# A graph layer on one core: reciprocal root by GpSimd's power, cosines compared in PSUM, counts masked straight from PSUM

### Which function is being tuned?

```python
h = relu(layernorm(x))                      # x: (64, 128, 1024); statistics over the last axis
x_avg = h.mean over the batch               # one vector of 128 for each of 1024 nodes
x_norm = x_avg / max(norm(x_avg), 1e-12)
sim = (x_norm @ x_norm.T + 1.0) * 0.5       # 1024 x 1024
adj = (sim + gumbel0 > 1.0 - sim + gumbel1)
adj_sym = clip(adj + adj.T, 0, 1)
nmask = clip(adj_sym + eye, 0, 1)
common = nmask @ nmask.T
W = adj * where(adj_sym * (common > 1) > 0, common / common.max() * common, 0)
deg = W.sum(axis=0); dinv = where(deg > 0, deg ** -0.5, 0)
Wn = dinv[:, None] * W * dinv[None, :]
out = x + (Wn applied over the nodes to h @ weight) + bias
```

### Which lines change?

GpSimd makes the reciprocal root with one power (exponent -0.5) and two small operations in place of six, and ScalarE's Sqrt and VectorE's reciprocal ahead of it go. The difference of the two gumbel planes is made by VectorE beforehand (seven of eight blocks ahead of the batch sum), every block having a buffer, and the cosine block in PSUM is compared with it directly. The copies of counts to fp16 go to ScalarE, VectorE masks the counts straight from PSUM into fp16, with three row buffers in PSUM in place of two, and ScalarE squares the masked counts. The degrees come from products of the masked counts with themselves, whose diagonals VectorE takes out and reduces. The splits for the first plain pairs move to ScalarE (high parts) and into the loop of the comparisons (low parts). GpSimd keeps its two additions a unit and does nothing after the first pass.

```diff
-        gum = [goutf[:, 0:2 * N], goutf[:, 2 * N:4 * N], nm_f[:, 2 * N:4 * N], xring_f[:, 0:2 * N],
-               xring_f[:, 2 * N:4 * N], nm_f[:, 0:2 * N]]
-        sim_h = [region_a[:, s, :] for s in (0, 1)]
-        one_m = [region_a[:, s, :] for s in (2, 3)]
-        score0 = [region_a[:, s, :] for s in (4, 5)]
-        score1 = [region_a[:, s, :] for s in (6, 7)]
+        region_f = region_a[:, :, :].rearrange("p a n -> p (a n)")
+        gum = ([goutf[:, 0:2 * N], goutf[:, 2 * N:4 * N], nm_f[:, 2 * N:4 * N], xring_f[:, 0:2 * N],
+                xring_f[:, 2 * N:4 * N]] + [region_f[:, 2 * N * s:2 * N * (s + 1)] for s in range(3)])
+        less = [g[:, 0:N] for g in gum]
...
+        gram_ps = xwp[0]
+        row_ps = big + [xwp[1]]
...
-            sp.wait_ge(xsum_made, 2)
-            sp.wait_ge(xw_done, CACHED)
-            load_gumbel(5)
-            for i in range(G_RING, NB):
-                sp.wait_ge(adj_made, sim_upto(i - G_RING))
+            for i in range(5, NB):
+                for s in range(8 + 2 * (i - 5), 10 + 2 * (i - 5)):
+                    sp.wait_ge(h_made, 4 * GROUPS - 15 + s)
                 load_gumbel(i)
...
-            def newton(q, y_ready, count, signal, base):
-
-                pool.wait_ge(y_ready, count)
-                y, v, t = y0[:, q, :], ve4[:, q, :], nt[:, q, :]
+            def spread(q, count, signal, base):
+
+                pool.wait_ge(ve_made, count)
                 r, m = rn[:, q, 0, :], rn[:, q, 1, :]
-                nc.gpsimd.tensor_tensor(t, y, y, ALU.mult).then_inc(pool_step, 1)
+                nc.gpsimd.tensor_tensor(r, ve4[:, q, :], minus_half[:, :], ALU.pow).then_inc(pool_step, 1)
                 pool.wait_ge(pool_step, base + 1)
-                nc.gpsimd.tensor_tensor(t, t, v, ALU.mult).then_inc(pool_step, 1)
+                nc.gpsimd.tensor_tensor(m, mv[:, q, :, 0], r, ALU.mult).then_inc(pool_step, 1)
                 pool.wait_ge(pool_step, base + 2)
-                nc.gpsimd.tensor_tensor(t, threes[:, :], t, ALU.subtract).then_inc(pool_step, 1)
-                pool.wait_ge(pool_step, base + 3)
-                nc.gpsimd.tensor_tensor(r, y, t, ALU.mult).then_inc(pool_step, 1)
-                pool.wait_ge(pool_step, base + 4)
-                nc.gpsimd.tensor_tensor(m, mv[:, q, :, 0], r, ALU.mult).then_inc(pool_step, 1)
-                pool.wait_ge(pool_step, base + 5)
                 nc.gpsimd.tensor_tensor(m, zeros[:, :], m, ALU.subtract).then_inc(signal, 1)
...
-            for p, (i, c0, c1) in enumerate(SIM_PIECES):
-                pool.wait_ge(onem_made, p + 1)
-                pool.wait_ge(g_loaded[i % G_RING], 16 * (i // G_RING + 1))
-                if i >= 2:
-                    pool.wait_ge(adj_made, sim_upto(i - 2))
-                nc.gpsimd.tensor_tensor(score1[i % 2][:, c0:c1], one_m[i % 2][:, c0:c1],
-                                        gum[i % G_RING][:, 2 * c0 + 1:2 * c1:2], ALU.add).then_inc(score1_made, 1)
-
-            for i in range(NB - 1):
-                pool.wait_ge(ahi_made, i + 1)
-                nc.gpsimd.tensor_tensor(a_lo[:, i, :], a_m[:, i, :], a_hi[:, i, :],
-                                        ALU.subtract).then_inc(alo_pool, 1)
...
             act.wait_ge(xw_kept, 4)
-            act.wait_ge(a_lo_made, 6)
-            for e in range(2):
-                nc.scalar.activation(op_plain(1, e, 0), kept_xw(2 + e), ACT.Copy).then_inc(a_hi_made, 5 if e else 1)
-
-
-            for p, (i, c0, c1) in enumerate(SIM_PIECES):
-                act.wait_ge(sim_done, p + 1)
-                if i >= 2:
-                    act.wait_ge(score0_made, sim_upto(i - 2))
-                nc.scalar.activation(sim_h[i % 2][:, c0:c1], big[i % 2][:, c0:c1], ACT.Copy, scale=0.5,
-                                     bias=0.5).then_inc(simh_made, 1)
-                act.wait_ge(simh_made, p + 1)
-                if i >= 2:
-                    act.wait_ge(score1_made, sim_upto(i - 2))
-                nc.scalar.activation(one_m[i % 2][:, c0:c1], sim_h[i % 2][:, c0:c1], ACT.Copy, scale=-1.0,
-                                     bias=1.0).then_inc(onem_made, 1)
+            for p in range(2):
+                if p:
+                    act.wait_ge(a_lo_made, 6)
+                for e in range(2):
+                    nc.scalar.activation(op_plain(p, e, 0), kept_xw(2 * p + e), ACT.Copy).then_inc(a_hi_made, 5 if e else 1)
 
 
             for i in range(0, NB, 2):
                 act.wait_ge(sym_done, i + 1)
                 nc.scalar.activation(nm_m[:, i, :], sym_ps[i], ACT.Sign).then_inc(nm_even, 1)
 
-            def high_a(p):
-                i, c0, c1 = PIECES[p]
-                act.wait_ge(a_made, p + 1)
-                nc.scalar.activation(a_hi[:, i, c0:c1], a_m[:, i, c0:c1], ACT.Copy).then_inc(ahi_made, 1)
-
-
-            for p, (i, c0, c1) in enumerate(PIECES):
-                act.wait_ge(common_done, p + 1)
-                act.wait_ge(c16_made, min(i + 1, NB - 1))
-                nc.scalar.activation(a_m[:, i, c0:c1], big[i % 2][:, c0:c1], ACT.Square,
-                                     scale=C_DOWN).then_inc(sq_common, 1)
-                if p >= NB:
-                    high_a(p - 1)
-                    continue
+
+            for i in range(NB + 1):
+                if i < NB - 1:
+                    act.wait_ge(upper_done, i + 1)
+                    nc.scalar.activation(c16[:, i, (i + 1) * P:N], row_ps[i % 3][:, (i + 1) * P:N],
+                                         ACT.Copy).then_inc(c16_made, 1)
                 if i >= 1:
-                    high_a(i - 1)
-            high_a(len(PIECES) - 1)
-
-            act.wait_ge(deg_done, 1)
-            nc.scalar.activation(col_s[:, :], deg_ps, ACT.Sqrt).then_inc(degs_made, 1)
+                    act.wait_ge(m_made, i)
+                    nc.scalar.activation(a_m[:, i - 1, :], m16[:, i - 1, :], ACT.Square).then_inc(a_made, 1)
+
+            act.wait_ge(deg_made, 2)
+            nc.scalar.activation(col_s[:, :], deg[:, :], ACT.Sqrt).then_inc(degs_made, 1)
...
-                    if not (first and u == 1):
-                        keep_rn(g - 2, u % 2)
-                    dve.wait_ge(sd_made, g + 1)
-                    nc.vector.reciprocal(y0[:, u % 2, :], sd[:, u % 2, :]).then_inc(y0_made, 1)
                     if more:
                         for k in range(1, 4):
                             tile_moments(*nxt, k)
+                    keep_rn(g - 1, (u + 1) % 2)
...
+            def make_less(i):
+
+                dve.wait_ge(g_loaded[i], 16)
+                nc.vector.tensor_tensor(less[i], gum[i][:, 1:2 * N:2], gum[i][:, 0:2 * N:2],
+                                        ALU.subtract).then_inc(less_made, 1)
+
+            for i in range(NB - 1):
+                make_less(i)
 
             dve.wait_ge(h_used, 2 * GROUPS)
             dve.wait_ge(pool_added, 2 * GROUPS + 1)
             for h in range(2):
                 nc.vector.tensor_tensor(halves(x_sum)[h], halves(sum_ps)[h], halves(pool_sum)[h],
                                         ALU.add).then_inc(xsum_made, 1)
+            make_less(NB - 1)
...
-            def make_score0(p):
-                i, c0, c1 = SIM_PIECES[p]
-                dve.wait_ge(simh_made, p + 1)
-                dve.wait_ge(g_loaded[i % G_RING], 16 * (i // G_RING + 1))
-                if i >= 2:
-                    dve.wait_ge(adj_made, sim_upto(i - 2))
-                nc.vector.tensor_tensor(score0[i % 2][:, c0:c1], sim_h[i % 2][:, c0:c1],
-                                        gum[i % G_RING][:, 2 * c0:2 * c1:2], ALU.add).then_inc(score0_made, 1)
-
-            make_score0(0)
+            def low_plain(p, e):
+
+                dve.wait_ge(a_hi_made, 6 * p + (6 if e else 1))
+                nc.vector.tensor_tensor(op_plain(p, e, 1), kept_xw(2 * p + e), op_plain(p, e, 0),
+                                        ALU.subtract).then_inc(a_lo_made, 5 if e else 1)
+
             for p, (i, c0, c1) in enumerate(SIM_PIECES):
-                if p + 1 < len(SIM_PIECES):
-                    make_score0(p + 1)
-                dve.wait_ge(score1_made, p + 1)
-                dve.wait_ge(score0_made, p + 1)
-                nc.vector.tensor_tensor(adj_m[:, i, c0:c1], score0[i % 2][:, c0:c1], score1[i % 2][:, c0:c1],
+                dve.wait_ge(sim_done, p + 1)
+                dve.wait_ge(less_made, i + 1)
+                nc.vector.tensor_tensor(adj_m[:, i, c0:c1], big[i % 2][:, c0:c1], less[i][:, c0:c1],
                                         ALU.is_gt).then_inc(adj_made, 1)
+                if 3 <= p <= 6:
+                    low_plain((p - 3) // 2, (p - 3) % 2)
 
 
             for i in range(1, NB, 2):
                 dve.wait_ge(sym_done, i + 1)
                 nc.vector.tensor_scalar(nm_m[:, i, :], sym_ps[i], 1.0, None, ALU.min).then_inc(nm_odd, 1)
 
-            def low_a(p):
-
-                i, c0, c1 = PIECES[p]
-                dve.wait_ge(ahi_made, p + 1)
```

(215 more changed lines are left out.)

12 lines of the change are left out of this document (removed).

### What does the profiler show before the change?

How to read it: one execution, slowest core, us unless ns; L and a number is a source line. 1 busy time by engine, 2 the same in 40 slices (tenths; PEclk the granted TensorE clock), 3 DMA queues, 4 the chain that set the end, 5 groups by cost and what they waited for, 6 DMA issues and landing times.

```text
span 892.5 us, 13744 instructions
## 1 busy us (share of the span) xinstructions
PE 808.2 (91%) x4734; PEld 420.6 (47%) x4734; DVE 665.6 (75%) x995; ACT 473.4 (53%) x533; POOL 140.4 (16%) x157
## 2 busy tenths in 40 slices
PE   1878776583999999999999999999999999999998
PEld 0434342343444455555555555555555555555553
DVE  7999979888997667666666677677677676666763
ACT  3778846244443655555555555555555555555550
POOL 3889837434000000000000000000000000000000
PEclk9988989695899999999999999999999999999999
DMA  9999812201043232222222222323322222222112
GB/s 355 407 322 329 332 48 94 95 1 48 0 142 139 105 121 109 95 94 94 94 94 94 94 94 97 115 107 115 122 102 94 94 94 94 94 94 95 48 60 82
DMA packets 29115, 109.48 MB, mean 123 GB/s; under 512 B 3360, under 2 KB 3488, under 8 KB 28064
## 3 DMA queue, kind: packets, MB, share of 16 engines
q1 hardware_dynamic: 29088, 109.13, 32.6%
HBM read 75.56 MB, written 33.55 MB: 122 GB/s over the span
## 4 chain that ended last, share of the span: by engine, by line
PE 76%; DVE 9%; POOL 7%; issue 5%; ACT 2%; DMA 1%; POOLq 0%; SPq 0%; DVEq 0%; ACTq 0%
PE psum L1198 60%; PE psum L1189 8%; PE psum L1217 5%; POOL tt L408 5%; DVE tt L787 2%; DVE region_a L823 2%; PE psum L1156 1%; DVE stats L634 1%; DVE stats L635 1%; DVE region_a L820 1%; ACT tt L439 1%; DMA xring<-in_x_dram 1%; DVE region_a L778 1%; PE psum L1178 0%; PE psum L1084 0%
## 5 line engine op out<-in xcount | busy, mean ns | idle before, releaser
L1198 PE MATMUL psum<-tt,aop 128*128 128x512 f16 x1260 | 279.1, 379 | 0.5 <-DVE gout L930 0.5
L1198 PE MATMUL psum<-tt,region_a 128*128 128x512 f16 x1260 | 279.1, 379 | 0.4 <-DVE gout L930 0.4
L1198 PEld LDWEIGHTS psum<-tt,aop 128*128 128x128 f16 x1260 | 122.1, 98 | 142.8 <-issue 1.0
L1198 PEld LDWEIGHTS psum<-tt,region_a 128*128 128x128 f16 x1260 | 122.0, 98 | 142.7 <-issue 0.9
L939 DVE SCALAR_TENSOR_TENSOR gout<-psum,w_back,gout 128x512 f32<-128x512 f32 x90 | 67.4, 749 | 64.8 <-PE psum L1198 64.8
L930 DVE SCALAR_TENSOR_TENSOR gout<-psum,w_back,xring 128x512 f32<-128x512 f32 x120 | 89.4, 746 | 23.9 <-PE psum L1198 22.7
L602 ACT ACTIVATE s<-psum 128x512 f32<-128x512 f32 x28 | 16.7, 597 | 152.9 <-PE psum L1189 152.9
L947 DVE TENSOR_TENSOR region_a<-region_a 128x1024 f16<-128x1024 f32 x56 | 68.6, 1225 | 33.0 <-ACT region_a L593 33.0
L1043 PE MATMUL psum<-tt,ident 128*128 128x512 f32 x128 | 68.9, 690 | 25.8 <-ACT tt L439 25.8
L1189 PEld LDWEIGHTS psum<-w,region_a 128*128 128x128 f16 x1344 | 79.7, 98 | 13.4 <-issue 0.5
L1189 PE MATMUL psum<-w,region_a 128*128 128x128 f16 x1344 | 84.2, 219 | 0.0
(11 more groups left out here) (150 smaller groups left out, 807.0 us busy)
## 6 DMA issues: line engine op xcount, KB each, us to landing
xring<-in_x_dram SPq DMA_DIRECT2D x96, 512.0 KB, 4.7
out_dram<-gout SPq DMA_DIRECT2D x64, 512.0 KB, 2.6
region_a<-in_x_dram SPq DMA_DIRECT2D x32, 512.0 KB, 6.4
gout<-in_L_gnn_gumbel_dram SPq DMA_DIRECT2D x4, 1024.0 KB, 6.4
tt<-in_L_gnn_gumbel_dram SPq DMA_DIRECT2D x2, 1024.0 KB, 8.2
xring<-in_L_gnn_gumbel_dram SPq DMA_DIRECT2D x2, 1024.0 KB, 12.0
gout<-in_adj_dram SPq DMA_DIRECT2D x1, 64.0 KB, 4.9
bias_c<-in_L_gnn_bias_dram SPq DMA_DIRECT2D x1, 0.5 KB, 16.0
```

Of the source, the lines that this page charges most:

```text
L1198: mm = nc.tensor.matmul(bank, a[:, j * P:(j + 1) * P], tt[:, t, part, j, :], start=(opens and j == 0 and a is hi and part == 0), stop=(j = ...
```

### How fast was the old version?

| | |
|---|---|
| time, median of 3 (range) | 895.45 us (894.08 to 896.74) |
| profiled execution, its time and span | 894.29 us, span 892.5 us |
| busy share TensorE / VectorE / ScalarE / GpSimd | 91% / 75% / 53% / 16% |
| first pass, to the last of GpSimd's additions | 8 to 121.5 us |
| sum and norms | 121.5 to 137.3 us |
| cosines and comparison | 137.3 to 168.5 us |
| rest of the symmetric adjacency | 168.5 to 178.6 us |
| counts, mask, degrees | 178.6 to 216.9 us |
| weights scaled and split, second pass | 216.9 to 892.5 us |

### What did the forecast say?

TensorE sets the unchanged second pass, so only its earlier start counts: 1 + 4 - 10.5 - 8 = -13.5 us, with 2 us more allowed for a looser first pass, gives 880 us, range 868 to 889 us.

### Did it help?

The edit saved 2.6% of the run time.

The changed kernel takes 871.58 us (median of 4, 870.29 to 872.70) against 895.19 us for the kernel before: a ratio of 0.9735, 95% interval 0.9712 to 0.9757, or 23.6 us less. The forecast was 880 us with a range of 868 to 889 us.

A forecast was written before the change was run, and what follows sets the result against it.

The forecast's parts named there:

- 2 us of allowance: Taken off the sum of -13.5 us for a first pass that loosens somewhat, giving 880 us.
- First pass: Unit of 6.55 us filled by GpSimd; about nothing expected from the changed operations, plus 1 us.
- the 0.9 us given to the power and the two operations behind it: First pass, GpSimd's small operations in the 6.5 us loop 0.9 + 4.8 + 0.1 + 0.7.
- End of the first pass: Seven differences of 1.2 us take turns with three GpSimd additions of 2.36 us; batch sum starts about 4 us later.
- Cosines: Cosine stage, VectorE busy 30.4 of 31.2 us before; some 16 us of VectorE and 20 us of TensorE after, gain 10.5 us.
- TensorE's term: TensorE's time after the change: about 20 us in the cosines with adjacency work between, 26 us with waits in the counts.
- The price of a comparison: Cosine stage: a VectorE comparison without GpSimd beside it takes about 1.2 us a row, against 3.23 us.
- Counts and degrees: From 38.3 us before: masking 1.6 us a row, TensorE sets 26 us, diagonals 2.5 us, scaling 2 us; gain about 8 us.
- Taking out the diagonals: Counts and degrees: VectorE's work on the diagonals adds some 2.5 us on the path to the scaling.
- Second pass: The part behind the change, its length set by TensorE; should keep its length and only start earlier.
- The feared case: GpSimd's power costs over 2 us in all 16 units' loops: about 30 us added, 15 us gained, 910 us; slower 0.05.

### Why was the prediction right in its direction and short in its size?

The forecast was 880 us, within 868 to 889 us, from 1 us and 4 us lost in and behind the first pass, 10.5 us gained in the cosines, 8 us gained in the counts, and 2 us of allowance. The kernel took 871.6 us. The stages below are measured on the two profiled executions.

**Main cause of the gain.** GpSimd and VectorE were taking turns at SBUF. In the kernel before, VectorE's scores, comparisons and maskings had both inputs in SBUF, and GpSimd's additions ran beside them. With GpSimd's work in those two stages cut to four columns and every VectorE instruction left as it was, the old kernel falls from 895.2 to 869.5 us, about as much as the whole change brings (871.6 us); its comparisons fall from 3.23 to 1.22 us. The change gets rid of the turns by leaving GpSimd nothing behind the first pass. It also takes one input from PSUM: with 18 GpSimd additions put beside the comparisons and maskings of the changed kernel they stay at 1.2 us, and the time rises by 4.6 us only. The Trainium skill, "SBUF — State Buffer", section "Who interferes with whom", has this as a rule: an instruction of VectorE with two SBUF inputs contends with a GpSimd instruction that reads SBUF, and one with at most one SBUF input outside the two-port modes doesn't. The traces agree: 0.29 to 0.85 us for the diagonal blocks (two inputs in SBUF), no change at 1.2 us for those with one in PSUM.

**First pass: forecast +1 us, less 2 us of allowance; measured +4.7 us.** The forecast had a unit (four batch entries) keep its 6.5 us: GpSimd does three small operations fewer, but VectorE's copy of eight numbers a partition and the variance now stand between GpSimd's second addition and its next power. The mechanism was right and a size was off. The copy does wait until GpSimd's second addition ends (copy 87.14 us, addition 87.11 us), and the variance and the next power do stand behind it. The missed term is the 0.9 us given to the power and the two operations behind it: the power takes 1.02 us and the three together 1.5 us with their gaps (80.77 to 82.31 us), so that the unit is 7.0 us and not 6.5 us. From the second unit to the last, 14 units take 98.2 us in place of 91.8 us; the second unit starts 1.6 us earlier, which leaves 4.7 us. With the copy moved forward alone the unit falls to 6.44 us and the kernel to 865.8 us. The power in place of four small operations and two hops over other engines is thus worth about 0.1 us a unit (6.54 to 6.44 us), and the copy's new place cost 0.55 us. The allowance of 2 us for a pass that loosens had no row behind it, and went the wrong way.

**End of the first pass: forecast +4 us; measured +4.4 us.** Right. The forecast had seven differences of two SBUF inputs take turns with GpSimd's last three additions, ahead of the batch sum. With the differences moved behind the sum, the sum starts 9.0 us behind GpSimd's last small operation instead of 14.5 us.

**Norms: not in the sum; measured +2.7 us, open.** The same 48 products took 11.3 instead of 8.6 us, at a mean granted TensorE clock of 0.54 instead of 0.80, 1.2 GHz for most of the stage. TensorE stood idle for 7.0 us just ahead of them, 2.7 us before the change. With the differences moved behind the sum it was idle for 1.5 us, and the norms took 10.4 us at 0.67. But this stage also differs between executions where nothing in it or ahead of it was changed: in the old kernel with GpSimd narrowed behind the first pass it took 10.25 us at a clock of 0.67. So no run shows how much of the 2.7 us is the change's.

**Cosines: forecast -10.5 us; measured -21.8 us.** This is the step that failed most. The forecast took the stage from one window, 137.3 to 168.5 us, 31.2 us long. The chain of work that ended last has the first cosine product at 131.4 us and the end of the comparison that TensorE waits for last at 170.2 us, so the stage was 38.8 us: 7.6 us of it lay outside the window, booked to the norms and the adjacency. The other 3.7 us are the new length, 17.0 us where 20.7 us were forecast. That was TensorE's term, put at about 20 us; TensorE is busy 15.7 us in the stage, at a granted clock of 1.00, 0.87 before. The price of a comparison was right (1.2 us, measured 1.22 us).

**Counts and degrees: forecast -8 us; measured -11.3 us.** The masking with its diagonal block came out at 1.22 + 0.29 = 1.5 us (forecast 1.6 us). What failed is TensorE's term. With its waits it was put at 26 us and took 22.4 us (168.2 to 190.6 us): its waits for other engines, 13.2 us in the stage before, are 1.2 us, and it is busy 21.2 us at a granted clock of 0.97, against 23.0 us at 0.80 before. Taking out the diagonals (2.5 us) and the way to the scaling (2 us) came as forecast, 4.6 us together, so that the stage is 27.0 us where 30.5 us were put.

**Second pass: forecast no change; measured 675.7 for 675.6 us.** Right. The adjacency between cosines and counts had no term of its own and changed by -0.4 us.

**Sum.** 4.7 + 4.4 + 2.7 - 21.8 - 0.4 - 11.3 + 0.1 = -21.6 us of span, against a forecast of -15.5 us. That the time fell within the range is in part luck: losses of some 9 us that were not forecast, and gains of some 15 us that were not either, partly made up for each other. The feared case, a power over 2 us, did not come: it takes 1.02 us.

### What carries over to other kernels?

Before a VectorE operation is priced, ask whether both its inputs lie in SBUF and what GpSimd does meanwhile; taking GpSimd out of two stages was here worth 27.2 us of their 33.1 us, and the saved passes 5.9 us at most; with one input from PSUM, VectorE's operations kept their length beside GpSimd. A tiny SBUF copy or scale can wait out a whole GpSimd operation, so it belongs where nothing hangs on it, not between the last statistic and the variance. Cut stages at events of the chain (first product, last comparison) and not at round times of a view, or part of the gain is booked to the neighbour. And compare a short stage in more than one execution before its change is explained: the norms took 8.6 and 10.25 us with the same instructions.

### What did the runs show of the hardware that was not expected?

- A GpSimd power on 128x4 numbers takes 1.02 us, five times the 0.20 us of a multiplication or subtraction of that size.
- The length of a VectorE copy of 128x8 numbers depends on its moment: 0.15 us between GpSimd's operations, 1.1 us on the mean of eight units of the kernel before, 1.7 us and once 2.29 us in the changed one. With the copy moved forward the wait doesn't vanish, it passes to the next small operation: the scale of 128x4 numbers that ends the variance took 1.18 us instead of 0.17 us and ended as the addition did, only now 0.1 us and not 0.65 us of GpSimd's time is lost.

```profile
69.39 1.18 DVE L585 TENSOR_SCALAR ve<-mv 128x4 f32<-128x4 f32 x1
```

- Statistics read from SBUF never waited: their mean was 0.67 to 0.68 us beside GpSimd's additions in the first pass, before the change, with it and with the copy moved, and they took 0.68 to 0.70 us in the changed kernel before the first addition started at 14.5 us. The Trainium skill, "SBUF — State Buffer", section "Who interferes with whom", counts copies and scales among the operations that can take the shared pair of ports; the 1.79 us copy and the 1.18 us scale agree with it.
- TensorE's granted clock was 0.87 in the cosine stage of the kernel before and 1.00 both in the changed kernel and in the old one with GpSimd's additions narrowed, and a product (L1108, L1026) took about 0.60 us instead of 0.66 us. Over whole executions the clock was 0.957 to 0.963 in seven of the kernel before and 0.972 to 0.974 in four with GpSimd narrowed. So with less time on VectorE and GpSimd in between, TensorE also got a higher clock.
